# Attention with a gated projection: in every eighth unit the last two key blocks' row sums by TensorE's products with ones, and the order of the work set anew

**Profiler page.** How to read it: one execution, slowest core, us unless ns; L and a number is a source line. 1 busy time by engine, 2 the same in 40 slices (tenths; PEclk the granted TensorE clock), 3 DMA queues, 4 the chain that set the end, 5 groups by cost and what they waited for, 6 DMA issues and landing times.

```text
span 1651.9 us, 34386 instructions
## 1 busy us (share of the span) xinstructions
PE 1594.6 (97%) x12219; PEld 691.5 (42%) x12219; DVE 1194.1 (72%) x1774; ACT 1128.6 (68%) x2721; POOL 1244.0 (75%) x1223
## 2 busy tenths in 40 slices
PE   9988999999999999999999999999999999999988
PEld 4333444434444444434444344444444444444433
DVE  7787777876778677696767967688676877666772
ACT  3467787576775777657876577756777577775663
POOL 0277678887788778886788767898678986688966
PEclk9999999999999999999999999999999999999999
DMA  7422422333224322242212422224312333122121
GB/s 214 122 49 62 91 51 55 97 88 75 53 61 109 81 62 53 76 118 66 62 50 78 125 62 60 58 67 122 83 48 65 89 80 72 48 57 76 45 69 52
DMA packets 177175, 125.82 MB, mean 76 GB/s; under 512 B 98966, under 2 KB 151446, under 8 KB 176556
## 3 DMA queue, kind: packets, MB, share of 16 engines
q1 hardware_dynamic: 176524, 123.23, 29.5%
q10 hardware_dynamic: 480, 0.39, 0.1%
HBM read 41.30 MB, written 16.96 MB: 35 GB/s over the span
## 4 chain that ended last, share of the span: by engine, by line
PE 71%; DVE 11%; issue 5%; POOL 5%; ACT 3%; SPq 3%; DMA 1%; ACTq 0%; POOLq 0%; DVEq 0%
PE pJ L612 28%; PE pO L856 12%; PE pJ L837 9%; DVE mx L1212 4%; PE pS L810 4%; POOL acc L1351 3%; PE pJ L833 3%; PE pJ L707 2%; PE pJ L708 2%; PE pJ L711 2%; SPq L1455 2%; DVE HL L1164 2%; PE pJ L776 2%; PE pJ L762 2%; DVE mx L1208 1%
## 5 line engine op out<-in xcount | busy, mean ns | idle before, releaser
L1351 POOL TENSOR_TENSOR acc<-acc,PT 128x512 f32<-128x512 f32 (+1 forms) x714 | 880.1, 1268 | 141.5 <-PE pO L856 137.2
L956 ACT ACTIVATE PT<-pJ 128x512 f32<-128x512 f32 (+1 forms) x1080 | 610.6, 582 | 290.3 <-PE pJ L837 272.8
L1212 DVE TENSOR_REDUCE mx<-pS 128x3 f32<-128x1536 f32 (+3 forms) x296 | 413.2, 1408 | 0.0
L837 PE MATMUL pJ<-QK 97*128 97x512 f16 (+3 forms) x1280 | 381.9, 317 | 4.2 <-ACT acc L956 1.0
L1208 DVE TENSOR_REDUCE mx<-pJ 128x1 f32<-128x512 f32 (+3 forms) x296 | 165.6, 571 | 129.1 <-PE pJ L815 65.0
L856 PE MATMUL pO<-PT,V 128*32 128x512 f32 (+2 forms) x2800 | 251.9, 481 | 0.7 <-ACT PT L956 0.6
L1194 DVE TENSOR_REDUCE mx<-pS 128x1 f32<-128x384 f32 (+3 forms) x242 | 153.9, 638 | 122.6 <-PE pS L793 121.7
L612 PE MATMUL pJ<-xT,wh_q 128*128 128x512 f16 x512 | 190.6, 380 | 0.0
L612 PE MATMUL pJ<-xT,wh_k 128*128 128x512 f16 x512 | 189.1, 379 | 1.0
L612 PE MATMUL pJ<-wh_v,xT 128*128 128x512 f16 x512 | 189.2, 379 | 0.1
L976 ACT ACTIVATE pS<-pS,a 128x128 f32<-128x128 f32 (+3 forms) x352 | 187.1, 535 | 0.0
(11 more groups left out here) (177 smaller groups left out, 2643.6 us busy)
## 6 DMA issues: line engine op xcount, KB each, us to landing
QK<-sg SPq DMA_DIRECT2D x762, 64.0 KB, 2.0
xs<-in_x SPq DMA_DIRECT2D x60, 256.0 KB, 3.2
xr<-in_x SPq DMA_DIRECT2D x58, 256.0 KB, 3.2
out<-xr SPq DMA_DIRECT2D x58, 256.0 KB, 2.5
QK<-aT SPq DMA_DIRECT2D x256, 1.0 KB, 1.7
QK<-in_x SPq DMA_DIRECT2D x8, 256.0 KB, 3.7
rq<-moved SPq DMA_DIRECT2D x88, 2.0 KB, 1.8
QK<-in_mqk SPq DMA_DIRECT2D x2, 512.0 KB, 9.5
```

Of the source, the lines that this page charges most:

```text
L837: ins = e.matmul(slot[:, to:to + 512 - q0], k4[0:97, j, kc], q4[0:97, j, q0:512], start=True, stop=True)
L956: e.activation(probabilities_at(i), bank("t", i)[:, 0:cols], ACT.Exp, scale=SS).then_inc(s_p, 1)
L1212: e.tensor_reduce(mx[:, par, part, :].rearrange("p (j q) -> p j q", q=4)[:, 0:3, qi], pS[:, :, c0:c0 + w], AX.X, ALU.max).then_inc(s_m0, 1)
L1351: e.tensor_tensor(a, a, PT[:, RING_AT[i] % NPT, 0:width * len(heads)].rearrange("p (j q) -> p j q", j=len(heads)), ALU.add).then_inc(s_ap, 1)
```

**Starting point.**

- median of 3 runs: 1655.1 us (1652.94 to 1658.58)
- the profiled execution, its own time: 1653.73 us
- its span: 1651.9 us
- PE busy: 1594.6 us (97%)
- DVE, ACT, POOL busy: 1194.1, 1128.6, 1244.0 us
- granted TensorE clock: 0.995 of full speed

**Computes.**

```python
def attn(x, Wq, bq, Wk, bk, Wv, bv, Wo, bo):      # x: (8, 1024, 512), 16 heads of 32
    q, k, v = (heads_of(x @ W.T + b) for W, b in ((Wq, bq), (Wk, bk), (Wv, bv)))
    scores = einsum('bhid,bhjd->bhij', q, k) / sqrt(32)
    im = arange(1024) % 256
    scores = where(im[:, None] >= im[None, :], scores, -1e30)
    return merged(einsum('bhij,bhjd->bhid', softmax(scores), v)) @ Wo.T + bo

xn = layernorm(x)
y = clip((xn @ sign(weights).T) * scale + bias, -100, 100)
out = x + attn(xn, ...) * silu(y)                 # all in float32
```

**Patch.** Units 3, 11, 19, ..., 59 join DIRECT with their key blocks 6 and 7: GpSimd no longer adds these blocks (256 columns of four heads in two tiles, and 128 columns of four heads in one tile), and direct_sums makes four products with ones for each of the two. The bank of the unit's sums is begun with block 6, which covers only the last 256 of 512 columns, so four 16-bit products with a new tile of zeros write the whole bank first; row_sums later adds the sum of acc into the same bank. The waits on the constants count one more. Of the table TM some 60 of its times are changed, most by less than 1, a few by up to 5.

```diff
@@ -37,37 +37,37 @@
 TM = {
...
-    "s0": (16.35, 24.7, 18.47, 21.6, 30.41, 33.34, 37.28),
+    "s0": (21.73, 24.7, 18.47, 16.35, 30.41, 33.34, 38.14),
...
-    "l": (8.56, 4.8, 0.13),
+    "l": (8.56, 4.8, 1.06),
...
-    "pv": ((0.83,), (0.22, 1.15, 1.55, 4.73)),
+    "pv": ((0.93,), (0.22, 1.15, 1.55, 4.73)),
...
-    "sm": (4.22, -0.05, 0.0, 2.79),
+    "sm": (4.32, -0.05, 0.0, 2.79),
...
-    "nrm": (-0.61, -0.2, 1.12, 3.81),
-    "out": (3.94, 5.7, 2.44),
+    "nrm": (-0.74, -0.37, 1.12, 3.12),
+    "out": (3.94, 5.7, 2.25),
...
@@ -160,6 +160,7 @@
 
 DIRECT = {n: (0, 1, 2, 3) for n in LATE}
 DIRECT.update({2: (0, 1, 2, 3), NU - 3: (4, 5, 6, 7), NU - 1: (4, 5, 6, 7)})
+DIRECT.update({n: (6, 7) for n in range(3, NU - 3, 8)})
 
 
 def direct(n, kb):
@@ -415,6 +416,7 @@
         identf = sb("identf", [P, P], F32)
         ones = sb("ones", [P, DK], F32)
         row32 = sb("row32", [P, P], F16)
+        zeros = sb("zeros", [P, DK], F16)
         brow = sb("brow", [P, D], F16)
         bqk0 = sb("bqk0", [P, 2, NG], F32)
         bqk = sb("bqk", [P, 2, NG], F32)
@@ -755,12 +757,18 @@
                         width, heads = T_TILES[first][2], len(T_TILES[first][3])
                         ln.wait_ge(s_p, last + 1)
                         ln.wait_ge(*bank_free("sm", n))
-                        ln.wait_ge(s_k, 3)
+                        ln.wait_ge(s_k, 4)
+                        begins = kb == DIRECT[n][0]
+                        if begins and width < 512:
+                            for j in range(4):
+                                e.matmul(bank("sm", n)[32 * j:32 * j + 32, :].rearrange("p (a c) -> p a c", a=4), zeros[:, :],
+                                         row32[:, :].rearrange("p (a c) -> p a c", a=1).broadcast_to([P, 4, P]), start=True, stop=False)
+                            begins = False
                         for j in range(4):
                             i, k = first + j // heads, j % heads
                             probs = probabilities_at(i)[:, k * width:k * width + width]
                             ins = e.matmul(bank("sm", n)[32 * j:32 * j + 32, 512 - width:512], ones[:, :], probs,
-                                           start=kb == DIRECT[n][0], stop=not ADDS_P[n] and kb == DIRECT[n][-1])
+                                           start=begins, stop=not ADDS_P[n] and kb == DIRECT[n][-1])
                         if not ADDS_P[n] and kb == DIRECT[n][-1]:
                             ins.then_inc(s_sm[n % NQS], 1)
 
@@ -1049,6 +1057,7 @@
                 yield -110
                 e.memset(ones[:, :], 1.0).then_inc(s_k, 1)
                 e.memset(row32[:, :], SW).then_inc(s_k, 1)
+                e.memset(zeros[:, :], 0.0).then_inc(s_k, 1)
                 e.memset(a16[:, :, :], 0.0).then_inc(s_k, 1)
                 yield -81.5
                 ln.wait_ge(s_bias, 16)
```

More of the change, by code:

```diff
@@ L39 @@
 TM = {
-    "s": ((18.35, 19.13, 21.98, 25.82, 32.91, 28.12, 35.47), (22.76, 19.49, 27.8, 18.27, 28.8, 32.32, 35.89), (25.43, 18.24, 22.69, 20.28, 33.66, 31.2, 35.48), (25.68, 19.9, 17.99, 22.85, 36.02, 36.31, 30.75)),
-    "s0": (16.35, 24.7, 18.47, 21.6, 30.41, 33.34, 37.28),
-    "e": ((-10.57, -7.01, 0.28), (11.68, 10.18, 12.39)),
-    "l": (8.56, 4.8, 0.13),
-    "held": (1.2, -0.38, 1.08, 1.63, 1.96, 1.12, 1.64, 0.12),
[12 rows of a table removed]
-    "gate": (-0.45, -1.52, 5.4, 4.97, 6.29),
-    "ln": ((-47.14, -44.4, -29.17, 31.64), (-75.58, 1.49, 7.65, 26.25), (-22.0, -0.11, -7.26, 8.65)),
+    "s": ((18.35, 19.13, 22.22, 25.79, 32.91, 28.12, 35.47), (22.23, 19.49, 27.82, 18.24, 28.8, 32.32, 35.89), (25.48, 19.91, 22.62, 18.4, 31.18, 33.88, 35.89), (25.68, 19.79, 18.51, 22.82, 30.75, 36.31, 35.55)),
+    "s0": (21.73, 24.7, 18.47, 16.35, 30.41, 33.34, 38.14),
+    "e": ((-10.47, -7.01, 0.28), (11.68, 12.49, 10.18)),
+    "l": (8.56, 4.8, 1.06),
+    "held": (1.25, -0.34, 1.08, 1.63, 1.84, 0.75, 1.64, 0.12),
[12 rows of a table added]
+    "gate": (-0.62, -1.52, 5.4, 4.97, 6.29),
+    "ln": ((-47.14, -44.4, -27.17, 31.64), (-76.04, 1.49, 7.65, 26.25), (-22.0, -0.11, -7.45, 8.65)),
     "mx": (0.62, 0.46, -0.12),
-    "sh": (1.39, 1.85),
-    "c": ((1.3, 1.07), (0.48, 1.32), (2.52, 1.36), (-0.95, 1.31)),
-    "ex": (0.14, 1.17),
+    "sh": (1.35, 1.8),
+    "c": ((1.3, 1.07), (0.48, 1.32), (2.49, 1.36), (-0.83, 1.31)),
+    "ex": (0.12, 1.17),
     "mv": (2.59,),
-    "stage": (-1.0, 0.18),
-    "hl": (-6.6, 0.27),
+    "stage": (-0.99, 0.18),
+    "hl": (-6.6, -0.13),
     "pr": (-0.2,),
     "add": (2.95,),
-    "nrm": (-0.61, -0.2, 1.12, 3.81),
-    "out": (3.94, 5.7, 2.44),
-    "hi": ((7.68, 7.32), (4.63, 7.61)),
+    "nrm": (-0.74, -0.37, 1.12, 3.12),
+    "out": (3.94, 5.7, 2.25),
+    "hi": ((7.36, 6.94), (4.58, 7.61)),
     "vst": (0.22,),
```

**Effect.** The edit hardly moved the run time (-0.24%).

The kernel after takes 1651.98 us (median of 11 runs, 1649.88 to 1654.52) against 1655.47 us before (11 runs, 1652.94 to 1658.58): ratio 0.9976, 95% interval 0.9967 to 0.9985, or by this ratio 4.0 us faster (2.5 to 5.5). The profiled execution took 1652.32 us, its span is 1650.5 us. PE is busy 1597.1 us (before 1594.6), POOL 1212.7 us (before 1244.0).

The account below looks back on a forecast made before the run. The prediction took TensorE, busy 97% of the span, as the bound, with GpSimd holding it up only at single points. Waits -11, products +7, bank +2, new times -3 gave -5 us, so 1650 us, range 1640 to 1660.

Parts of the forecast that it names:

- The waits: Row sums of odd units waiting on GpSimd: six waits, 12.2 us, nearly all at touched units; removal gives -11 us on TensorE.
- The products: TensorE, eight touched units: ones-products over 384 columns 0.65 us plus zero fill 0.22 us, together 0.87 us; +7 us.
- The forecast's higher price: Ones-products at 1.0 us, by the 3.38 us row of direct sums; in the slower case, with serial zero products, 1661 us.
- The four zero products: Zero fill before the ones-products: side by side 0.22 us; in the slower case one after another, 0.87 us.
- The held bank: One of four pJ banks held from block 6 to the row sum, some eight tiles, eight places: +2 us allowed.
- The new times: Changed times may win back some 3 us of TensorE's other waits, of which those on DVE's maxima are 11.0 us.

Follow-up runs that it names:

- the first four experiments: Against the kernel before: move with the old times 1.0022; new times alone 1.0065; additions left out 0.9937; the same with the bank held early 0.9969.

**Why the prediction came out right in its total, and which of its terms did not.**

Main cause: TensorE, the bottleneck, no longer waits for GpSimd's last additions at the ends of units 11, 19, ..., 51, six waits of 12.2 us in all, while the changed order keeps the price of the replacement low. With the additions left out and nothing in their place (the row sums then lack two key blocks) the kernel was 10.4 us faster (ratio 0.9937). With the old order the new products and the held bank cost 14.1 us, more than that gain (1.0022); with the new order they cost 6.9 us, and 0.9976 remained. Neither half gains alone: the move without the new times took 1657.3 us, the new times without the move 1664.4 us, both beside 1653.7 us of the kernel before.

What remained is of the size of the clock's part. At a recorded mean clock of 0.995 the kernel before took 1651.8 to 1652.6 us (3 runs) and the kernel after 1652.0 to 1654.5 us (4 runs of another session), so at one clock no gain is seen; but its mean clock is 0.9957 against 0.9932, 4.1 us of 1654 (an estimate). By this reading the waiting time that the move saves TensorE is spent on the new products and the held bank, and the clock that falls less often is what is left over. The forecast had no term for the clock.

Point by point:

- The waits. The forecast took nearly all of the six waits on GpSimd, 12.2 us, to lie at changed units and to be worth 11 us. All six lie there, and leaving the additions out was worth 10.4 us. The size was right and the reason incomplete. TensorE's waits alone do not carry it: of the 10.4 us some 3.6 are clock, by the estimate that the mean granted clock rose from 0.9932 to 0.9954, times 1654 us; at equal recorded clock, 0.995, leaving the additions out was worth some 7 us. Behind three of the six waits in the profile before, the clock fell: 0.58 in the 4 us from 367 us on. Between 156 and 1568 us none of the six profiles without the waits has such a fall, and both profiles with the waits have three.
- The products. The forecast had 0.65 us at each of eight places for products with ones over 384 columns and 0.22 us for the four products that write zeros first, 7 us in all. The trace after shows 0.65 and 0.23 us. As steps between kernels they cost 8.8 us in the old order and 4.6 us in the new, each uncertain by some 3 us, and 7 fits both. The forecast's higher price, 1.0 us from a row of direct sums of 3.38 us, came from a row inside the stretch at the lower clock (granted clock 0.58 from 367 to 371 us before): at full clock the same sixteen products take 2.15 us from start to start (367.66 to 369.81 us after). The four zero products do run side by side: they start within 0.23 us, where one product of 512 columns takes 0.22 us. The Trainium skill, "TensorE: Matmul & The Clock Gate", section "Part 3: Packing small matmuls — row/col tiling", says that products that use different 32x32 tiles of the array, each with its own slice of the output, run in it at the same time; the trace agrees, by these 0.23 us.
- The held bank. The change sets one of the four PSUM banks that TensorE's products share aside from the first of the new products until the row sum, and the forecast allowed 2 us for it. That was too little for the old order: setting the bank aside early, without the products, cost 5.3 us (give or take 2.9) with the old times, eight waits of a projection on ScalarE, 5.9 us in the profile, where none stood before. With the new times it was 2.3 us (give or take 4.1) and the same wait 0.9 us, and there the forecast's 2 us fits.
- The new times. The forecast took them to win back 3 us, out of TensorE's other waits, of which it named those on VectorE's maxima. Here its mechanism failed. From the move with the old times (1.0022) to the kernel after (0.9976) they are worth 7.6 us (give or take 2.3), the largest miss of a term, and not at the maxima, whose wait was 9.6 us with the old times and the move and is 9.7 us after; the new order even takes on 6.5 us more of another wait, scores products on the gate's reader of their bank (3.4 to 9.9 us), with or without the move. What they do is lower the price of the hold and the products, 14.1 us down to 6.9 us. Without either they are worth nothing (0.9937 against 0.9934), and with the additions still on GpSimd they cost 10.7 us, of which the clock (0.9897 against 0.9932) is about 5.8 us.
- The sum. Forecast -11 + 7 + 2 - 3 = -5 us; measured, with the new times as the last step, -10.4 + 8.8 + 5.3 - 7.6 = -3.9 us, and -4.0 us by the direct comparison. In this order of the steps two misses, +3.3 on the bank and -4.6 on the new times, nearly cancelled. With the new times put ahead of the hold and the products the same total is -10.4 - 0.5 + 2.3 + 4.6 = -4.0 us, with misses of +2.5 on the new times and -2.4 on the products. Either way the total is nearer to the forecast than its terms, and that part is luck: the new times showed no worth of their own (0.5 us, give or take 3.7), only one together with the move.

What stays open: how the new times lower the price (which of the sixty do it was not tried one by one, and the profiled execution of the move with the old times, its fastest of twelve, has as little idle time of TensorE as the kernel after, 53.6 against 53.4 us), and how the 6.9 us divide between hold and products in the new order, 2.3 and 4.6 us with intervals wider than their difference. That the waits cause the falls of the clock is the reading of eight profiles and of the mean clocks, not of a run that idled TensorE and did nothing else; and why the clock fell behind three of the six waits and not behind the others is not shown. Whether the zero fill is needed was not tried. The Trainium skill, "PSUM — Partial Sum Buffer", section "The four PSUM rules", says that on this chip a product that starts a group clears the written marks of its whole bank in its partitions, so that a later product without the start overwrites what has not been written; by that rule the first product with ones would serve without the zeros, and the fill's own time, 8 x 0.23 = 1.8 us by the trace after, would be won (an estimate). No run here shows it.

**What to carry to other kernels.**

Where one engine is busy 97% of the time, taking 30 us of work from another is worth only the bottleneck's waits at the few places where the other comes last, and, if the bottleneck's clock falls behind such a wait, that much more. Look at the granted clock in the few microseconds behind each long wait. Work moved onto the bottleneck has a second price beside its duration, the time for which it holds a shared buffer; measure it by itself, by reserving the buffer without doing the work. And an order of the work can be tied to one division of labour: here neither the move nor the new order gained alone, so judge such a pair together.

**What the runs showed of the hardware that was not expected.**

- Single waits of only 2.0 to 2.3 us on TensorE stood ahead of stretches at 1.2 GHz in some places and not in others, in one execution and at the same point of different units. In the 4 us behind the row sum the granted clock was 0.57 at 367 us, 0.60 at 568 and 967 us, and 1.00 at 768 and 1167 us; TensorE had been busy 1.94, 1.73, 1.76, 1.99 and 1.75 us of the 4 us ahead.
- So executions of one kernel spread with the clock: the 18 runs of the kernel before that stood beside the first four experiments had mean clocks of 0.991 to 0.996 and times of 1651.6 to 1657.5 us; the new times alone, with waits at the same six row sums, had 0.988 to 0.992 and 1660.3 to 1667.0 us. A single profile of such a kernel can miss the effect by several microseconds.
